# Softmax denominators from ones columns beside the values, exponents nine units behind the scores, and a mixture-of-experts stage in two groups of four batches

## The diff under test

It replaces the separate ones matmuls. Each slice of the widened values `vz` now has 32 columns, 16 for two heads' values and 16 of them ones, so that one matmul gives numerators and denominators in the same accumulator on different partitions. ACT copies the whole accumulator to `avs` (`gather`), and SP moves it into rows by 16 small DMAs for each batch (`move_rows`); the logarithm and exponent of the denominators come four units later. Exponents run nine units behind the scores in place of six. The last stage is split in two groups of four batches: the first group's norm, transposes, router and choice of experts lie between the last units of attention, its eleven tiles come directly after attention, its shared expert behind them, and then the second group follows from norm to tiles. The features are copied by DVE in place of ACT, DVE takes `weigh(n)` ahead of `gate(n + 1)`, and the weights of the last stage are loaded early.

```diff
-LAG = 6
+LAG = 9
...
-        vz = fb("vz", [P, 2, 2, 4, 160], F32)
-        oz = fb("oz", [P, 160], F32)
+        vz = fb("vz", [P, 2, 2, 4, 4, 32], F32)
+        avs = fb("avs", [P, 2, 2 * H], F32)
+        moved = fb("moved", [P, 2, 2, H], F32)
         lden = fb("lden", [P, H], F32)
         rden = fb("rden", [P, 2, H], F32)
         rmask = fb("rmask", [P, 2, H], F32)
         oadd = fb("oadd", [P, 2, H], F32)
-        num = fb("num", [P, 2, H], F32)
...
+            if kind == "exp" and n >= UNITS - LAG:
+                return pairs[2 - (n - UNITS + LAG) % 2]
...
+            if kind == "exp" and n >= UNITS - LAG:
+                return ("exp", n - 2)
...
-            sp.wait_ge(added, STEPS * 2)
-            for n in range(TILES):
-                sp.wait_ge(tapped[n], STEPS * 3)
-            sp.wait_ge(xdone, B)
+            def move_rows(b):
+
+                sp.wait_ge(av_sb, b + 1)
+                need(sp, o_scaled, b - 1)
+                for kind in (1, 0):
+                    for p in range(0, P, 2 * XD):
+                        r, cb = p // 32, p // 16 % 2
+                        sp.dma_start(moved[p:p + 16, b % 2, kind], avs[32 * r + 16 * kind:32 * r + 16 * kind + 16, b % 2, cb * H:(cb + 1) * H]).then_inc((num_moved, den_moved)[kind][b % 2], 16)
+
+            sp.wait_ge(late_set, 2)
             for dst, name in ((sgt, "shared_gate_t"), (sut, "shared_up_t"), (rwt, "router_t")):
                 sp.dma_start(dst[:], d[name].rearrange("(c p) n -> p c n", p=P)).then_inc(ffn_loaded, 16)
             sp.dma_start(sdt[:], d["shared_down_t"].rearrange("(c p) n -> p c n", p=NIH)).then_inc(ffn_loaded, 16)
             sp.dma_start(iota8[:], d["iota8"]).then_inc(ffn_loaded, 16)
             sp.dma_start(spread[:], d["spread"]).then_inc(ffn_loaded, 16)
+            for b in range(B):
+                move_rows(b)
...
+            pool.wait_ge(late_set, 2)
+            for e in range(2):
+                for n in range(2):
+                    g.memset(vz[:, n, :, :, e::2, 2 * XD + e * XD:2 * XD + (e + 1) * XD].rearrange("p s r g c -> p (s r) g c"), 1.0).then_inc(late_set, 1)
             widen(0)
             for h in range(2 * B):
                 if h == 3:
                     load_experts()
-                if h >= 4 and h % 2 == 0:
-                    weigh(h // 2 - 2)
                 split_max(h)
                 if h % 2 == 0:
                     if h // 2 + 2 < B:
                         mask_x(h // 2 + 2)
-                    if h >= 4:
-                        add_x(h // 2 - 2)
-                    if h // 2 + 1 < B:
-                        widen(h // 2 + 1)
+                    if h >= 2:
+                        widen(h // 2)
+                if h >= 5 and h % 2 == 1:
+                    weigh(h // 2 - 2)
+                    add_x(h // 2 - 2)
...
+            def gather(b):
+                act.wait_ge(o_psum, 4 * b + 4)
+                need(act, den_moved[b % 2], 128 * (b // 2))
+                need(act, num_moved[b % 2], 128 * (b // 2))
+                s.activation(avs[:, b % 2], avb, ACT.Copy).then_inc(av_sb, 1)
+
             def inverse(b):
-                act.wait_ge(o_psum, 4 * b + 4)
+                act.wait_ge(den_moved[b % 2], 128 * (b // 2 + 1))
                 need(act, den_exp, b)
-                s.activation(lden[:], avb[:, H:2 * H], ACT.Ln).then_inc(den_ln, 1)
-                need(act, o_scaled, b - 1)
-                s.activation(num[:, b % 2], avb[:, 0:H], ACT.Copy).then_inc(num_sb, 1)
+                s.activation(lden[:], moved[:, b % 2, 1], ACT.Ln).then_inc(den_ln, 1)
                 act.wait_ge(den_ln, b + 1)
                 need(act, den_masked, b - 1)
                 s.activation(rden[:, b % 2], lden[:], ACT.Exp, scale=-1.0).then_inc(den_exp, 1)
...
                 m = n - LAG - 10
                 if m >= 0 and m % 8 == 0:
+                    gather(m // 8)
+                if m >= 4 and m % 8 == 4:
                     inverse(m // 8)
                 if n >= 4 and n % 4 == 0 and n // 4 + 1 < 2 * B:
                     q_split(n // 4 + 1)
-            inverse(B - 1)
-
-            norm_act(act, 3, slice(0, B))
-            for b in range(B):
-                act.wait_ge(ft_psum, b + 1)
-                cols = slice(b * T, (b + 1) * T)
-                s.activation(ft[:, :, cols], bank[b % 2][:, 0:H].rearrange("p (c t) -> p c t", c=CH), ACT.Copy).then_inc(ft_sb, 1)
-                act.wait_ge(ft_sb, b + 1)
-                s.activation(ftb[:, :, cols], ft[:, :, cols], ACT.Copy).then_inc(ftb_sb, 1)
-            act.wait_ge(lg_max, 2)
-            s.activation(expl[:], logit[:], ACT.Exp).then_inc(lg_exp, 1)
-            for n in range(2 * G):
-                act.wait_ge(sh_psum, n + 1)
-                need(act, sh_h, n - 1)
-                s.activation(sigf[:, n % 2], psum[0:NIH, 4 + n % 2, :], ACT.Sigmoid).then_inc(sh_sig, 1)
-            act.wait_ge(comb_psum, 1)
-            s.activation(combt[:], bank[2].bitcast(F16)[0:2 * NE, :], ACT.Copy).then_inc(comb_rows, 1)
-            for n in range(G * WT):
-                act.wait_ge(gu_psum, n + 1)
-                need(act, gated, n - 1)
-                s.activation(sig[:, n % 2], psum[:, 4 + n % 2, :], ACT.Sigmoid).then_inc(gate_sig, 1)
+                if n == 56:
+                    norm_act(act, 3, slice(0, NB))
+                if n == UNITS + LAG - 3:
+                    route_exp(0)
+            comb_copy(0)
+            gather(B - 1)
+
+            for n in range(WT):
+                gate_sigmoid(n)
+                if n == 3:
+                    s.preload_act_table_set("natural_log_exp_and_others")
+                    inverse(B - 1)
+            s.preload_act_table_set("natural_log_exp_and_others")
+            norm_act(act, 4, slice(NB, B))
+            shared_sig(0)
+            shared_sig(1)
+            route_exp(1)
+            shared_sig(2)
+            shared_sig(3)
+            comb_copy(1)
+            for n in range(WT, G * WT):
+                gate_sigmoid(n)
...
+            def features(gr):
+                for j in range(NB):
+                    b = gr * NB + j
+                    cols = slice(b * T, (b + 1) * T)
+                    dve.wait_ge(ft_psum, gr * NB + j // 2 * 2 + 2)
+                    v.tensor_copy(ft[:, :, cols], tbank[gr][j // 2][:, j % 2 * H:(j % 2 + 1) * H].rearrange("p (c t) -> p c t", c=CH)).then_inc(ft_sb, 1)
+                dve.wait_ge(ft_sb, (gr + 1) * NB)
+                cols = slice(gr * TOK, (gr + 1) * TOK)
+                v.tensor_copy(ftb[:, :, cols], ft[:, :, cols]).then_inc(ftb_sb, 1)
...
+
+            def scores(gr):
+                if gr == 0:
+                    dve.wait_ge(ffn_loaded, 96)
+                dve.wait_ge(lg_psum, gr + 1)
+                v.tensor_copy(logit[:, gr].rearrange("p b e -> p (b e)"), lbank[gr][:, 0:NB * NE]).then_inc(lg_sb, 1)
+                dve.wait_ge(lg_sb, gr + 1)
+                v.tensor_reduce(nmax[:, gr], logit[:, gr], AX.X, ALU.max).then_inc(lg_max[gr], 1)
+                dve.wait_ge(lg_max[gr], 1)
...
+                if n == 54:
+                    moments(dve, 3, slice(0, NB))
+                if n == 58:
+                    normalize(dve, 3, slice(0, NB))
+
+            features(0)
+            scores(0)
+            choose(0)
...
             gate(0)
-            for n in range(G * WT):
+            for n in range(WT):
+                weigh(n)
+                if n + 1 < WT:
+                    gate(n + 1)
+                if n == 6:
+                    moments(dve, 4, slice(NB, B))
+            normalize(dve, 4, slice(NB, B))
+            shared_h(0)
+            shared_h(1)
+            features(1)
+            scores(1)
+            add_ffn(0)
+            choose(1)
+            shared_h(2)
+            shared_h(3)
+            gate(WT)
+            for n in range(WT, G * WT):
+                weigh(n)
                 if n + 1 < G * WT:
                     gate(n + 1)
-                weigh(n)
-                if n == WT + 1:
-                    add_ffn(0)
             add_ffn(1)
 
...
-                        pe.wait_ge(v_wide, 2 * b + 2)
-                        need(pe, num_sb, b)
-                        need(pe, den_ln, b)
+                        pe.wait_ge(v_wide, 4 * b + 4)
+                        need(pe, av_sb, b)
                         if b == 0:
-                            pe.wait_ge(late_set, 4)
+                            pe.wait_ge(late_set, 6)
                 for r in range(4):
                     ps = slice(32 * r, 32 * r + 32)
-                    t.matmul(avb[ps, 0:H], vz[:, b % 2, st, r, 32 * gq:32 * gq + 32], et[:, gn % 4, r, st], start=(gq == 0 and st == 0), stop=False, skip_group_check=True)
-                for r in range(4):
-                    ps = slice(32 * r, 32 * r + 32)
-                    mm = t.matmul(avb[ps, H:2 * H], oz[:, 32 * gq:32 * gq + 32], et[:, gn % 4, r, st], start=False, stop=(gq == 3 and st == 1), skip_group_check=True)
```

(184 more changed lines are left out.)

44 lines of the change are left out of this document (13 added, 31 removed).

## What the kernel has to compute

```python
# cross attention: 16 heads of 8 features, 256 columns against 256 columns per batch
q = Wq @ target + bq; k = Wk @ source + bk; v = Wv @ source + bv
dot = einsum('bhdt,bhds->bhts', q, k) / sqrt(8)
dot = mask * dot - (1 - mask) * 1e6
amap = softmax(dot, axis=-1) * mask
out = einsum('bhts,bhds->bhdt', amap, v)
# mixture of experts: 8 experts of 176 rows, the best 2 of each token, one shared expert
shared_out = sigmoid(flat @ shared_gate.T) * (flat @ shared_up.T) @ shared_down.T
weights = softmax(flat @ router_w.T); top_w, top_idx = top_k(weights, 2)
ge, ue = einsum(xb, wg), einsum(xb, wu)              # bfloat16
de = einsum('nei,ehi->neh', sigmoid(ge) * ue, wd)
out = x + shared_out + sum_e(comb[:, e] * de[:, e])
```

## Baseline

| what | value |
|---|---|
| time, median of 3 runs (lowest to highest) | 974.76 us (969.64 to 976.74) |
| the profiled execution's own time; its span | 970.83 us; 968.9 us |
| busy: PE / PE weight loads / DVE / ACT / POOL | 88% / 57% / 74% / 63% / 55% |
| attention, from its first maximum to its last value matmul | about 712.6 to 862.5 us |
| last stage, from there to the end | about 106 us |
| one maximum of a unit on DVE (L1095), 64 of them | mean 1.221 us |
| one exponent of a unit on ACT (L799), 64 of them | mean 1.024 us |
| granted clock of PE at 760-850, 870-880, 880-890, 910-920 us | 1.00, 0.50, 0.50, 0.62 |

### One profiled run, no edit

One profiled execution on the slowest core, in us unless ns is written; L12 is line 12 of the kernel. 1 busy time (PEld: TensorE's weight loads), 2 busy tenths in 40 slices (PEclk: granted clock), 3 DMA queues, 4 the chain that ended last, 5 costly groups with the idle time before them and its releaser, 6 DMA issues. The chain is left out here.

```text
span 968.9 us, 22769 instructions
## 1 busy us (share of the span) xinstructions
PE 851.0 (88%) x7883; PEld 556.4 (57%) x7920; DVE 715.6 (74%) x1204; ACT 611.9 (63%) x1028; POOL 537.3 (55%) x671
## 2 busy tenths in 40 slices
PE   3478999999999999999999999988678988959887
PEld 3245766776776677677667667755423444425443
DVE  7768888888888888888888888845566566642255
ACT  3368877877887887788788778732225455543221
POOL 6339769769769769778687694643032213231000
PEclk9989999999999999999999999999759999986799
DMA  6102011011011010010110100000002300000000
GB/s 187 54 1 77 2 34 35 2 33 32 0 32 31 1 32 10 23 32 0 32 32 0 32 11 1 2 1 1 1 1 34 59 2 1 2 27 1 0 22 23
DMA packets 30324, 21.94 MB, mean 23 GB/s; under 512 B 3015, under 2 KB 29319, under 8 KB 30140
## 3 DMA queue, kind: packets, MB, share of 16 engines
q1 hardware_dynamic: 27547, 16.89, 6.0%
q0 software_dynamic: 2720, 4.29, 2.2%
HBM read 22.68 MB, written 1.05 MB: 24 GB/s over the span
## 5 line engine op out<-in xcount | busy, mean ns | idle before, releaser
L961 DVE SCALAR_TENSOR_TENSOR y<-psum,cwh,y 128x508 f32<-128x508 f32 (+2 forms) x384 | 281.6, 740 | 19.6 <-ACT y L679 13.6
L474 POOL TENSOR_TENSOR ct<-lm,levels 128x256 f16<-128x256 f32 x224 | 151.6, 699 | 18.4 <-DVE lm L984 18.4
L460 POOL TENSOR_TENSOR sql<-sq,sqh 128x1024 f16<-128x1024 f32 x32 | 68.3, 2135 | 128.0 <-ACT sq L726 128.0
L679 ACT ACTIVATE y<-psum,cwh 128x512 f32<-128x512 f32 x128 | 99.4, 776 | 52.3 <-PE psum L1223 52.3
L1239 PE MATMUL psum<-wo,vt 128*128 128x256 f32 x512 | 126.0, 389 | 1.2 <-DVE y L961 1.0
L799 ACT ACTIVATE et<-psum 128x1024 f32<-128x1024 f32 x64 | 65.5, 1024 | 58.9 <-PE psum L1534 58.9
L1239 PEld LDWEIGHTS psum<-wo,vt 128*128 128x128 f32 x512 | 92.3, 190 | 11.9 <-DVE y L961 2.0
L1095 DVE TENSOR_REDUCE mx<-psum 128x4 f32<-128x1024 f32 x64 | 77.7, 1221 | 25.9 <-PE psum L1513 25.9
L1223 PE MATMUL psum<-xth,whi 128*128 128x512 f16 x256 | 78.7, 390 | 8.4 <-DVE y L961 5.3
L941 DVE TENSOR_TENSOR ux<-ux,psum 128x512 f16<-128x512 f16 x64 | 43.9, 686 | 53.3 <-PE psum L1321 52.2
L1223 PE MATMUL psum<-xtl,whi 128*128 128x512 f16 x256 | 78.4, 388 | 0.0
(11 more groups left out here) (214 smaller groups left out, 2012.1 us busy)
## 6 DMA issues: line engine op xcount, KB each, us to landing
wraw<-in_L_attn_Wv SPq DMA_DIRECT2D x32, 128.0 KB, 2.7
wo<-in_L_attn_Wo SPq DMA_DIRECT2D x16, 256.0 KB, 2.8
wraw<-in_L_attn_Wk SPq DMA_DIRECT2D x16, 128.0 KB, 2.5
wraw<-in_L_attn_Wq SPq DMA_DIRECT2D x16, 128.0 KB, 2.7
x<-in_x SPq DMA_DIRECT2D x8, 128.0 KB, 4.3
maskrow<-in_mask_row POOLq DMA_DIRECT2D x1, 1024.0 KB, 5.0
xt<-in_ctx SPq DMA_DIRECT2D x1, 1024.0 KB, 6.0
out<-x SPq DMA_DIRECT2D x8, 128.0 KB, 1.8
```

The source lines that it names most:

```text
L460: g.tensor_tensor(lo, f, hi, ALU.subtract).then_inc(sq_split, 1)
L474: g.tensor_tensor(dst, src, pick.unsqueeze(1).to_broadcast([P, NB, T // (2 * m), m]), ALU.mult).then_inc(masked[l], 1)
L679: s.activation(y[:, n], ubank[n % 2].rearrange("p (j t) -> p j t", j=NB), ACT.Identity, scale=cwh[:, (a.c // 2) % 2, n, TAPS - 1:TAPS], bi ...
L961: v.scalar_tensor_tensor(out=y[:, n, :, sh:], in0=u[:, :, 0:T - sh], scalar=cwh[:, (a.c // 2) % 2, n, TAPS - 1 - sh:TAPS - sh], in1=y[:, n ...
```

## Timing with the edit

Change in run time: -3.9%.

The changed kernel takes 936.58 us, the median of 4 runs (934.79 to 938.38), against 975.6 us before (969.64 to 976.74): ratio 0.961, 95% interval 0.957 to 0.965.

What follows compares the result with a forecast made beforehand. PE was taken to limit attention at about 6.8 us for four units, DVE close behind. Attention's 28 us and the last stage's 16 made 44, with some 4 more from the clock: 927 us, 8 times in 10 between 911 and 942.

Steps and rivals of the forecast that it cites:

- 28 us were forecast: Attention: 35 us less from the faster pace, 4 back for a longer drain, perhaps 3 for preparation inside it; about 28 gained.
- The longer drain: End of attention: three more units to drain give 4 us back, the first group's transposes and router inside it perhaps 3.
- The pace without the ones: Attention: four units lose 1.7 us of ones matmuls and most of a 0.71 us wait, reaching about 6.8 us.
- Three more units of distance: Attention, scores to exponents: should take most of PE's 0.71 us wait once in four units, for 4 us more drain.
- 16 us were forecast: Last stage: gain of about 16 us from hidden preparation and faster tiles, less table reloads and the last batch's move.
- 4 more from the clock: Beyond the 44 us of both stages: some 4 us more from a better clock.
- 12, 6 and minus 3: Last stage: about 12 us from preparation in the drain, 6 from 22 tiles, about 3 lost to table reloads and last move.
- the hidden preparation and the idle wait: Start of last stage: 9.05 us idle PE, then transposes and router, in the drain for four of eight batches; about 12 us.
- The forecast's counter-case: Attention: 16 small moves per batch hold up ACT and PE over 7 us in each of eight batches; about 985 us, chance 0.03.
- Two tiles: Last stage: two tiles fall from 3.80 to 3.2 us with the older product first; 6 us over 22 tiles.
- The reloads of ACT's tables: Last stage: reloads between sigmoid and logarithm, together with the last batch's move, cost about 3 us.

## Review

### Why the time was right and its parts were not

The main cause of the 39 us is the regrouped last stage. With the new attention and the old last stage the kernel took 974.68 us, no different from before (ratio 0.997 to 1.004); with the last stage in two groups it took 936.58 us. The last stage itself went from 105.8 to 73.5 us, attention from 150.5 to 146.5. The regrouped stage was not run with the old attention, so what it would give there is not shown.

**Attention: 28 us were forecast, 4 came.** That PE set the pace before was right: with zero matmuls in place of the ones, at the same clock, four units still took 8.45 us of the 9.03. The longer drain cost 3.7 us (28.6 us from the last query copy to the last value matmul, before 24.9), where 7 were allowed. Two steps failed.

- *The clock.* The forecast let the remaining matmuls run at the clock of before, and it was the removal of work that changed it: the granted clock went from 1.00 to a swing between 1.00 and 0.50 (0.93 to 0.75 over the whole of attention), and four units took 7.7 us or 10.2 us by it, 8.94 us on the mean, against 9.03 before. With zero matmuls put back in every unit, as many as were removed, the clock was 1.00 throughout and the time 933.35 us; with zeros only where PE waits in front of the transposes of the maxima it was 1.00 too, and the time 924.99 us. So the low clock cost the changed kernel about 11.6 us, some 9 of them in attention, and added work that fills a wait gives them back. The zeros change no result and leave the moves and the order as they are, so here it was the matmuls that PE executes that kept the clock up.
- *The pace without the ones.* It was put at 6.8 us for four units: 9.03 less 1.7 for the ones and some 0.5 for a wait. At full clock it measured 7.66 us, 0.79 below the 8.45 with zeros in every unit, so the ones are worth about half of the 1.7 even then. PE now waits for DVE's maxima in front of the shifted scores (0.47 and 0.18 us in one group) and for the query rows in front of the transposes (0.73 us). Over 16 groups the 0.86 us between 6.8 and 7.66 are 14 us of the forecast gain.

The Trainium skill, page "TensorE: Matmul & The Clock Gate", section "What's actually happening", says that the throttled clock is the default and that activity releases it. This case's traces agree for the two kernels with zeros, at 1.00 against 0.50 to 1.00 without. They do not show it for the kernel with the exponents back at six units behind, which stayed at 0.50 with PE 9.81 of 10 us busy.

**Three more units of distance** between scores and exponents were to remove most of a wait of 0.71 us in four units, at 4 us more drain. With the distance back at six and the rest kept the kernel took 967.8 us, 31 us more: the clock stayed at 0.50 and four units took 11.34 us. The distance is worth several times its wait here, through the clock; why the clock stayed low there is open.

**The last stage: 16 us were forecast and 4 more from the clock, 32 came.** The forecast's parts for the stage, 12, 6 and minus 3, add up to 15 and not 16. Three terms can be read; they overlap, and no run takes all 32 us apart.

- *The first group prepared early.* With its preparation behind the last units instead of between them the kernel took 948.54 us, so this alone is worth 12 us, the lower clock while PE waits included. That is all that the forecast gave to the hidden preparation and the idle wait together.
- *The wait.* Before, PE stood 9.05 us idle behind attention; with the new attention and the old last stage it was 19.07 us, since 16 small moves for the last batch come ahead of its denominators. In the changed kernel the first group's tiles run meanwhile. The forecast's counter-case, that the moves hold up ACT and PE in each of eight batches, by over 7 us, came true only at the end: with the old last stage ACT waited 0.41, 2.94 and 6.23 us for the moves of the last three batches, and in the changed kernel never. Of the 9.05 us before, an estimated 3.4 were the load of the weights alone: the norm of the first batch was done at about 868.8 us (a row of 5.12 us for eight batches from 868.19), and PE began at 872.21. Loading the weights early, with nothing else changed, was not tried.
- *The clock and the pace.* The granted clock of the last stage rose from 0.81 to 0.96. The down products of the shared expert took 7.20 and 5.89 us before and 3.72 us each after, with the same sixteen records; the router took 6.84 us for eight batches and 1.95 and 1.85 us for four each. Together that is 8.7 us where 4 were forecast from a better clock. Two tiles went from 3.80 to 3.45 us, 3.9 us for 22 tiles where 6 were forecast.

How much the clock alone is worth in the old last stage stays open: with PE kept busy behind attention the kernel before took 974.09 us, no less, because the clock fell again further on (0.78 at 880 us, 0.50 at 910 us). The reloads of ACT's tables between sigmoid and logarithm, priced at 3 us together with the last batch's move, are there, 1.28 us each, and PE waited 0.80 and 1.20 us for products behind two of them. The Trainium skill, page "ScalarE: Activation LUTs", section "What ACT_TABLE_LOAD costs", gives about 1283 ns for the load, and the trace agrees.

The total came within 10 us of the forecast because an attention put 24 us too good and a last stage put 12 to 16 us too poor partly cancelled; that the time fell into the range was luck.

### What to carry to other kernels

Where PE sets the pace, taking matmuls away can lower its clock, as it did here (0.93 to 0.75 over attention): price the rest at half clock as well, and look at the granted clock of the stretch before and after. If PE then has fixed waits, matmuls that add zeros there can pay for themselves (here 11.6 us). A serial preparation between two stages can be cut so that its first part runs in the drain of the stage ahead (here 12 us) and its slow tail, here the last batch's moves, under the first group's work.

### What the runs showed of the hardware that was not expected

Without the ones matmuls and with exponents six units behind the scores, PE's records show 9.81 of 10 us busy, and the clock stayed at 0.50 for 170 us. The kernel before has the same distance and the ones matmuls; it was 9.21 us busy at 720 to 730 us at 0.51, and at 730 to 750 us it stood at 1.00. With zeros in the waits PE was 9.24 to 9.55 of 10 us busy at 1.00. The busy share of the records, which grows when the same matmuls run slower, does not tell in these runs which level the clock will take. What else decides was not tried.
